# Where a unit's jobs stand on the matrix engine, and VectorE's order in the attention stage of a decoder layer

### What is the reference?

```python
x = x + self_attention(_layernorm(x))                  # 32 batches x 256 tokens x 256
x = x + cross_attention(_layernorm(x), ctx_1024, mask) # 120 context rows per batch
x = x + ffn(_layernorm(x))                             # 256 -> 768 -> 256, fake-quantised

# self_attention: 16 heads of 16; token i sees j with j <= i and i - j < 64
q, k, v = (x @ Wq + bq), (x @ Wk + bk), (x @ Wv + bv)
attn = softmax(where(allowed, einsum('bhqd,bhkd->bhqk', q, k) * 0.25, -1e30))
out = einsum('bhqk,bhkd->bhqd', attn, v) @ Wo + bo
# cross_attention: the same with k, v from the context, logits + mask * -1e9
# ffn: o = qdq(qdq(gate * sigmoid(gate)) * up); each qdq scales by the maximum of the whole tensor
return o @ w_down.T
```

### What was edited?

On VectorE the subtraction that makes `self_u` moves from behind the cross maximum to directly behind the self maximum. On the matrix engine the jobs of a unit move from behind its products with v to directly behind its self scores, ahead of the self products with v, the cross scores and the cross products with v. The job D3 (transposition of h) moves from unit 1 to unit 3, ahead of B1, its normalisation on ScalarE from unit 0 to unit 1, and D3 and P2 exchange their banks.

```diff
@@ -69,7 +69,7 @@
 CROSS_LAG = 2
 
 
-JOBS = [["P1", "X1"], ["P3", "D3"], ["P2"], ["B1"], ["X2", "B2"], ["D1"], ["P4", "B3"], ["B4", "D2"]]
+JOBS = [["P1", "X1"], ["P3"], ["P2"], ["D3", "B1"], ["X2", "B2"], ["D1"], ["P4", "B3"], ["B4", "D2"]]
 ORDER = [j for slot in JOBS for j in slot]
 STAGE = {"P1": PREP, "P2": PREP, "P3": PREP, "P4": PREP, "B1": MID, "B2": MID, "B3": MID, "B4": MID,
          "X1": MID, "X2": MID, "D1": END, "D2": END, "D3": LAST}
@@ -115,7 +115,7 @@
 
 
 
-BANK_JOBS = [["P1", "P3", "P2", "X2", "D1", "B3", "D2"], ["X1", "D3", "B1", "B2", "P4", "B4"]]
+BANK_JOBS = [["P1", "P3", "D3", "X2", "D1", "B3", "D2"], ["X1", "P2", "B1", "B2", "P4", "B4"]]
 
 
 def job_before(it, job):
@@ -707,11 +707,11 @@
                     for k in range(UNITS):
                         if it.has(SELF):
                             scores_self(it, k)
+                        for name in JOBS[k]:
+                            job(it, name)
                         weighted_values(A, it, k)
                         scores_cross(it, k)
                         weighted_values(C, it, k)
-                        for name in JOBS[k]:
-                            job(it, name)
                         transposes(A, it, k)
                         transposes(C, it, k)
 
@@ -819,7 +819,7 @@
                             apply_norm(LN1, xn, x_in[:, it.par(LOAD), :, :], it.batch(LOAD), "P1", it.has(LOAD - 1))
                         if k == 5 and it.has(MID):
                             apply_norm(LN2, xn2, x1, it.batch(MID), "B3", it.has(MID - 1))
-                        if k == 0 and it.has(LAST):
+                        if k == 1 and it.has(LAST):
                             apply_norm(LN3, h, x2, it.batch(LAST), "D3", it.has(LAST - 1))
 
                 act.wait_ge(s_init, 1)
@@ -842,6 +842,13 @@
                     if both[0]:
                         dve.wait_ge(A.s_scores, unit(b, k))
                         dve.tensor_reduce(out=A.mx[:, r, :], in_=s3, axis=AX.X, op=ALU.max).then_inc(A.s_max, 1)
+                    if both[0]:
+                        dve.wait_ge(A.s_max, unit(b, k))
+                        if k >= 2 or it.has(SELF - 1):
+                            dve.wait_ge(A.s_t, unit(b, k - 2))
+                        dve.scalar_tensor_tensor(out=A.u[:, r, :].rearrange("p (h n) -> p h n", h=HU), in0=s3,
+                                                 scalar=SHIFT / LOGIT, in1=wide(A.mx[:, r, :], P),
+                                                 op0=ALU.add, op1=ALU.subtract).then_inc(A.s_u, 1)
                     if both[1]:
                         dve.wait_ge(C.s_scores, unit(b2, k2))
                         if k2 >= 2 or it.has(off2 - 1):
@@ -854,13 +861,6 @@
                     if both[1]:
                         dve.wait_ge(C.s_y, unit(b2, k2))
                         dve.tensor_reduce(out=C.mx[:, r2, :], in_=y3, axis=AX.X, op=ALU.max).then_inc(C.s_max, 1)
-                    if both[0]:
-                        dve.wait_ge(A.s_max, unit(b, k))
-                        if k >= 2 or it.has(SELF - 1):
-                            dve.wait_ge(A.s_t, unit(b, k - 2))
-                        dve.scalar_tensor_tensor(out=A.u[:, r, :].rearrange("p (h n) -> p h n", h=HU), in0=s3,
-                                                 scalar=SHIFT / LOGIT, in1=wide(A.mx[:, r, :], P),
-                                                 op0=ALU.add, op1=ALU.subtract).then_inc(A.s_u, 1)
 
                 def normalise(it, k):
```

### What did one profiled run look like?

One profiled execution on the slowest core, in us unless ns is written; L12 is line 12 of the kernel. 1 busy time (PEld: TensorE's weight loads), 2 busy tenths in 40 slices (PEclk: granted clock), 3 DMA queues, 4 the chain that ended last, 5 costly groups with the idle time before them and its releaser, 6 DMA issues. The chain is left out here.

```text
span 2144.3 us, 57085 instructions
## 1 busy us (share of the span) xinstructions
PE 1512.0 (71%) x19716; PEld 1212.2 (57%) x19716; DVE 1795.1 (84%) x3020; ACT 1259.6 (59%) x2132; POOL 1073.4 (50%) x923
## 2 busy tenths in 40 slices
PE   0388998988988988988988998499997000000499
PEld 0267887877877877877777876344443000000488
DVE  6578898888988988988988987478887899999686
ACT  0156777766766766766776776344443666566232
POOL 4037777766766766866766777300000444544000
PEclk9799999999999999999999998699998555555699
DMA  2133343333334333433333332156664666665797
GB/s 86 44 102 111 106 130 100 119 102 107 119 93 118 116 88 115 119 94 114 110 110 109 103 110 77 50 203 240 229 243 175 221 235 227 242 224 205 254 333 238
DMA packets 285834, 317.38 MB, mean 148 GB/s; under 512 B 52656, under 2 KB 185024, under 8 KB 285632
## 3 DMA queue, kind: packets, MB, share of 16 engines
q1 hardware_dynamic: 264384, 280.77, 40.7%
q10 hardware_dynamic: 21248, 33.56, 4.2%
HBM read 169.62 MB, written 138.15 MB: 144 GB/s over the span
## 5 line engine op out<-in xcount | busy, mean ns | idle before, releaser
L1010 POOL TENSOR_TENSOR self_p_lo<-self_p,self_p_hi 128x512 f16<-128x512 f32 x256 | 296.8, 1159 | 272.5 <-ACT self_p L736 224.9
L1592 PE MATMUL bank<-w_down_t,o_hi 128*128 128x256 f16 x384 | 105.8, 276 | 366.0 <-DVE o_lo L1552 366.0
L1010 POOL TENSOR_TENSOR cross_p_lo<-cross_p,cross_p_hi 120x512 f16<-120x512 f32 x256 | 296.2, 1157 | 9.8 <-ACT cross_p L736 9.8
L996 POOL TENSOR_TENSOR cross_u<-cross_y,cross_mx 128x480 f32<-128x480 f32 x256 | 252.6, 987 | 78.9 <-DVE cross_mx L856 74.3
L1592 PEld LDWEIGHTS bank<-w_down_t,o_hi 128*128 128x128 f16 x384 | 38.0, 99 | 371.4 <-DVE o_lo L1552 366.5
L1397 POOL TENSOR_TENSOR o_prod<-o_g_n,o_sig 128x1536 f32<-128x1536 f32 x32 | 153.9, 4810 | 182.6 <-DVE o_sig L1419 182.6
L844 DVE TENSOR_REDUCE self_mx<-bank 128x4 f32<-128x512 f32 x256 | 175.7, 686 | 39.7 <-PE bank L570 34.2
L1187 ACT ACTIVATE stage<-bank 128x512 f32<-128x512 f32 x192 | 114.8, 598 | 150.1 <-PE bank L1169 142.4
L734 ACT ACTIVATE self_p_hi<-bank 128x512 f16<-128x512 f32 x256 | 153.2, 598 | 81.9 <-PE bank L604 81.8
L849 DVE SCALAR_TENSOR_TENSOR cross_y<-bank,mask_c 128x480 f32<-128x480 f32 x256 | 167.4, 654 | 37.8 <-PE bank L588 37.2
L734 ACT ACTIVATE cross_p_hi<-bank,shift 120x512 f16<-120x512 f32 x256 | 179.4, 701 | 14.8 <-PE bank L604 14.5
(11 more groups left out here) (202 smaller groups left out, 5546.4 us busy)
## 6 DMA issues: line engine op xcount, KB each, us to landing
raw_scratch<-stage SPq DMA_DIRECT2D x64, 768.0 KB, 3.5
q_stack<-q_scratch SPq DMA_DIRECT2D x192, 128.0 KB, 2.6
o_g_in<-raw_scratch SPq DMA_DIRECT2D x32, 768.0 KB, 4.5
u_in<-raw_scratch SPq DMA_DIRECT2D x32, 768.0 KB, 6.2
o_scratch<-o_sb ACTq DMA_DIRECT2D x32, 768.0 KB, 3.6
o_in<-o_scratch SPq DMA_DIRECT2D x16, 1536.0 KB, 9.6
q_scratch<-q_t SPq DMA_DIRECT2D x64, 256.0 KB, 2.3
x_scratch<-x SPq DMA_DIRECT2D x64, 256.0 KB, 2.1
```

Source lines behind the costliest of these rows:

```text
L996: pool.tensor_tensor(C.u[:, r, :].rearrange("p (h n) -> p h n", h=HU), C.y[:, r, :].rearrange("p (h n) -> p h n", h=HU), C.mx[:, r, :].uns ...
L1010: pool.tensor_tensor(att_.p_lo[0:n, kk % 4, :], att_.p32[0:n, kk % 2, :], att_.p_hi[0:n, kk % 4, :], ALU.subtract).then_inc(att_.s_lo, 1)
```

### What were the times without the change?

| | |
|---|---|
| median of 3 runs | 2142.25 us (2134.4 to 2142.45) |
| the profiled execution's own time | 2146.09 us |
| its span | 2144.3 us |
| PE busy | 1512.0 us (71%) |
| VectorE (DVE) busy | 1795.1 us (84%) |
| ScalarE (ACT) busy | 1259.6 us (59%) |
| GpSimd (POOL) busy | 1073.4 us (50%) |

### What was expected?

No engine has much room in the attention stage; VectorE's new waits of 6.2 us plus 0.6, less 3.6 absorbed by old idle time, make net 3.2 us a batch, 102 us over 32 batches: 2244 us, range 2160 to 2315 us.

### Faster or slower?

The edit cost 7.8% of the run time.

The changed kernel takes 2307.33 us (median of 4 runs, 2305.53 to 2308.91) against 2140.99 us (4 runs, 2134.4 to 2142.45) before: a ratio of 1.0783, 95% interval 1.0758 to 1.0808, or 166 us slower. The forecast was 2244 us in a range of 2160 to 2315 us.

A forecast was written before the change was run, and what follows sets the result against it.

The forecast's parts named there:

- The mechanism: Attention stage: VectorE, with only the maximum and `self_u` to do (about 1.35 us), waits for cross scores standing behind a unit's jobs.
- Unit 7: Attention stage, unit 7: B4 needs B3's low part, then D2; VectorE newly waits 3.06 + 0.98 - 1.35 = 2.7 us a batch.
- The other units: Attention stage, new VectorE waits per batch: unit 1 1.0 us, unit 2 0.7, unit 4 0.9, unit 6 0.9.
- `self_u` directly behind the maximum: VectorE, attention stage: `self_u` directly follows the maximum it reads, which costs 0.6 us more a batch.
- What the old idle time absorbs: VectorE, attention stage: of 5 us old idle time a batch (56 us in 400), 3.6 us absorb new losses.
- The faster outcome that the prediction named: Matrix engine runs nearly a unit ahead, jobs done before cross scores are needed: 2107 us; chance 0.17 faster by over 0.5%.

### Why was the prediction right in its direction and its range, and too small in its size?

The main cause of the 166 us is the place of the jobs on the matrix engine. Ahead of the cross scores they cost 203 us (2307.3 us against 2104.7 with the jobs put back and all else kept). VectorE's new order gains 33 us by itself and the moved transposition of h 6; with the jobs early and neither of them the loss is 327 us (2468.0 us against 2141.0). Of the 203 us, 153 come back when only the cross scores go ahead of the jobs (2154.3 us).

**The mechanism: right.** The prediction said that VectorE, with only the self maximum and `self_u` to do, would wait for cross scores standing behind the jobs and the self weighted values (the products with v). Its wait for them rose from 14.0 to 73.7 us in 400 us, while its own work stayed the same (3020 instructions). The trace shows the engines taking their instructions in program order: in unit 7 the matrix engine stood 1.57 us at a projection whose input VectorE had not written, and the cross scores behind it did not pass. The Trainium skill (PSUM — Partial Sum Buffer, Engine vs sequencer instructions) says that VectorE's queue is strictly first in, first out and that matmuls start and complete in program order; the trace agrees with that 1.57 us.

**Unit 7, forecast 2.7 us a batch of waiting: measured 2.88.** Unit 7 has the jobs B4 and D2. From the first matmul of B4 to `cross_y` the prediction had 4.04 us; the trace has 837.02 to 841.07, 4.05 us. The rest of the difference is that B4 started 0.23 us behind the self maximum (836.79), at whose start the forecast had put it, less 0.05 us by which VectorE's own two operations took longer. With only unit 7's jobs put back behind the weighted values the kernel took 2240.4 us, 67 us less, a third of the 203 us that the jobs' place costs.

**The other units, forecast 3.5 us a batch: measured 4.4.** By unit the new waits were: unit 1 1.07 (forecast 1.0), unit 2 0.99 (0.7), unit 4 0.86 (0.9), unit 6 1.20 (0.9), unit 3 0.30 (none). Unit 0's 0.90 is not counted as new: it is, as before the change, in every second batch only. The sum of the new waits, unit 7's with them, was thus 7.3 us instead of 6.2.

**`self_u` directly behind the maximum, forecast 0.6 us a batch: measured 1.0.** In a unit without a wait, VectorE's four score operations took 2.57 us instead of 2.45, which over eight units a batch is 1.0 us, an estimate from this one unit. The kernel before, then the changed one, VectorE in unit 5:

```profile
828.63 0.68 DVE L844 TENSOR_REDUCE self_mx<-bank 128x4 f32<-128x512 f32 x1
829.23 0.65 DVE L849 SCALAR_TENSOR_TENSOR cross_y<-bank,mask_c 128x480 f32<-128x480 f32 x1
...
831.08 0.68 DVE L906 SCALAR_TENSOR_TENSOR cross_o_t<-bank,cross_o_t 128x512 f16<-128x512 f32 x1
```

```profile
827.93 0.68 DVE L844 TENSOR_REDUCE self_mx<-bank 128x4 f32<-128x512 f32 x1
828.64 0.69 DVE L849 SCALAR_TENSOR_TENSOR self_u<-bank,self_mx 128x512 f32<-128x512 f32 x1
...
830.50 0.68 DVE L906 SCALAR_TENSOR_TENSOR cross_o_t<-bank,cross_o_t 128x512 f16<-128x512 f32 x1
```

**What the old idle time absorbs, forecast 3.6 us a batch: the step that missed, together with the waits.** The forecast took 3.6 of about 5 us of old idle time a batch, with eleven batches in 400 us; there were 10.2, and VectorE's waits for other engines were 4.2 us a batch. Of these 1.2 us stay (0.9 in unit 0's cross scores, 0.3 at its self maximum), so 3.0 were recovered. The wait for cross scores, 14.0 us in the 400, lay almost whole (12.7 us) in unit 0 of every second batch, where the matrix engine itself stops for 1.7 to 2.2 us twice with no other engine named; the change does not take such stops away (up to 3.0 us after it). The net by these rows is 7.3 + 1.0 - 3.0 = 5.3 us a batch where 3.2 was forecast. VectorE's unit 0 came every 39.2 us before (from 609.80 to 923.64 us in eight batches) and every 44.4 us after (from 625.01 to 980.01), 5.2 us more; 32 batches of that are 165 us, and the last cross maximum of the stage came 161 us later (1521.2 us against 1360.4). All three terms erred towards less loss: over 32 batches the waits by 35 us, `self_u`'s place by 13 and the absorbed idle time by 19, 67 us together, where the forecast was short by some 64.

**The faster outcome that the prediction named did not happen, since the jobs do not only stand early but wait.** It was that the matrix engine, freed of the wait for `self_u`, runs nearly a unit ahead and has the jobs done before VectorE asks for cross scores: 2107 us. The matrix engine was indeed freed of most of the wait for `self_u` (32.1 to 8.6 us), yet could not run ahead: its projections waited for what VectorE wrote in the unit before (23.3 us of PE for `xn_t` alone). With the jobs last, an earlier `self_u` is worth something: VectorE's order alone shortened that wait to 18.3 us and brought the kernel from 2142.2 to 2108.8 us, near those 2107 us but without the jobs' move.

**What stays open.** With the cross scores ahead of the jobs the kernel is still 50 us slower than with the jobs last (2154.3 against 2104.7 us). Its trace shows late transposes (ScalarE waits 54.5 us for them in 400, 28.7 with the jobs last) and late self scores (31.3 us, 13.2), but no run separates the two. Why VectorE waits longer there at unit 0 of every second batch (19.9 us for self scores in 400, 7.4 with the jobs last), and for what reason the matrix engine stops at that place, was not tried.

### What carries over to other kernels?

On an in-order engine that serves several consumers, put first what the engine with the least room needs next, and put work that waits for that same engine last; here two short matmuls behind 1.5 to 3 us of jobs cost 153 us. The price of such a move can be summed unit by unit from the trace before (time from the moved work to the consumer's start, less what the consumer has to do meanwhile); do not credit more old idle time against it than the waits that the move really removes. Test the parts of a change apart: here one part gained 33 us and was hidden by another that lost 203.

### What did the runs show of the hardware that was not expected?

Two whole-bank operations of VectorE start 0.60 us apart where the second does not read the first's result (828.63 to 829.23) and 0.71 us apart where it waits for it by a semaphore (827.93 to 828.64), though the first lasts 0.68 us in both. The second operations of the two pairs differ as well, but other pairs agree: in the changed kernel `cross_y`, which does not read `self_u`, starts 0.61 us behind it (828.64 to 829.25), and `cross_mx`, which reads `cross_y`, 0.68 us behind it (to 829.93), though `self_u` lasts 0.69 us and `cross_y` 0.65. The Trainium skill (VectorE: DVE Perf Modes, The DRAIN you can't avoid) reports copies for which a semaphore after each cost nothing extra. The pair here, a maximum and what reads it, differs by 0.11 us from a pair without the wait, and for it the measurement decides.

At unit 0 of every second batch, where the loop body starts anew, the matrix engine stops with nothing that the profile shows to wait for. In the changed kernel it is for instance 3.00 us ahead of the self scores at 845.25 us. In the kernel before it stops twice, 1.72 us ahead of the self scores at 844.42 us and 1.88 us in the midst of the self weighted values at 847.28; the cross scores stand behind the second stop, and VectorE waited 2.34 us for them. The cause was not tested. The changed kernel first, then the kernel before:

```profile
845.25 0.41 PE L565 MATMUL bank<-mask_b,ident_b 128*64 128x512 bf16 x2 [3.00 <-issue]
```

```profile
844.42 0.41 PE L565 MATMUL bank<-mask_b,ident_b 128*64 128x512 bf16 x2 [1.72 <-issue]
...
847.28 0.17 PE L635 MATMUL bank<-v,self_p_lo 128*64 128x17 f16 x1 [1.88 <-issue]
...
848.12 0.66 DVE L849 SCALAR_TENSOR_TENSOR cross_y<-bank,mask_c 128x480 f32<-128x480 f32 x1 [2.34 <-PE bank L588]
```
